# State space stage: TensorE spreads dt of unit u+1 and dtu of unit u+2 as one pair

**Profiler page.** How to read it: one execution, slowest core, us unless ns; L and a number is a source line. 1 busy time by engine, 2 the same in 40 slices (tenths; PEclk the granted TensorE clock), 3 DMA queues, 4 the chain that set the end, 5 groups by cost and what they waited for, 6 DMA issues and landing times. The chain is left out here.

```text
span 2634.2 us, 26813 instructions
## 1 busy us (share of the span) xinstructions
PE 2348.7 (89%) x9474; PEld 1014.0 (38%) x9474; DVE 1706.3 (65%) x1330; ACT 1057.0 (40%) x1203; POOL 1286.8 (49%) x546
## 2 busy tenths in 40 slices
PE   7987899878998789987768889999988899999998
PEld 3432343322433224332222245454431355555554
DVE  4799999999989999999995635554543411111111
ACT  3445554454544545445432434454432221111211
POOL 0689999999999999999982000000001200000000
PEclk9988999999999999999996699999995899999999
DMA  3211112211122111221112142322413021010110
GB/s 96 47 33 41 32 41 50 56 41 32 41 50 56 41 33 41 48 57 40 32 33 61 48 95 49 88 64 56 95 26 100 2 61 48 25 48 24 38 33 12
DMA packets 43314, 126.06 MB, mean 48 GB/s; under 512 B 11240, under 2 KB 12200, under 8 KB 42792
## 3 DMA queue, kind: packets, MB, share of 16 engines
q1 hardware_dynamic: 43176, 124.32, 19.1%
HBM read 32.99 MB, written 9.50 MB: 16 GB/s over the span
## 5 line engine op out<-in xcount | busy, mean ns | idle before, releaser
L704 POOL TENSOR_TENSOR hc<-hst,bc 128x1024 f32<-128x1024 f32 x384 | 908.6, 2386 | 114.4 <-DVE hst L641 108.4
L641 DVE TENSOR_TENSOR_SCAN hst<-pda,dbu 128x1024 f32<-128x1024 f32 x384 | 875.3, 2280 | 7.7 <-DVE dbu L632 7.5
L495 ACT ACTIVATE pda<-pda,a_neg 128x1024 f32<-128x1024 f32 x384 | 416.1, 1086 | 436.9 <-PE pda L328 433.7
L632 DVE TENSOR_TENSOR dbu<-pdtu,bc 128x1024 f32<-128x1024 f32 x384 | 461.8, 1203 | 57.7 <-PE pdtu L315 57.5
L328 PE MATMUL pda<-pdt,sel 128*128 128x512 f32 x768 | 290.1, 460 | 112.4 <-DVE hst L641 111.3
L315 PE MATMUL pdtu<-pdu,sel 128*128 128x512 f32 x768 | 312.3, 489 | 62.1 <-DVE dbu L632 60.0
L356 PE MATMUL py<-hc,ssum 128*32 128x256 f32 x3072 | 348.5, 526 | 17.2 <-POOL hc L704 16.6
L1672 DVE SCALAR_TENSOR_TENSOR termA<-pA,b,gA 128x1024 f32<-128x1024 f32 x16 | 20.6, 1285 | 462.7 <-PE pB L1537 462.7
L1579 ACT ACTIVATE hid<-ph,b 128x1024 f32<-128x1024 f32 x96 | 107.0, 1114 | 450.8 <-PE ph L1521 450.8
L328 PEld LDWEIGHTS pda<-pdt,sel 128*128 128x128 f32 x768 | 118.9, 195 | 369.6 <-DVE hst L641 273.2
L302 PE MATMUL pz<-xy,wbc 128*128 (+1 forms) x480 | 223.4, 553 | 6.1 <-issue 1.9
(11 more groups left out here) (209 smaller groups left out, 2575.7 us busy)
## 6 DMA issues: line engine op xcount, KB each, us to landing
pdt<-tH SPq DMA_DIRECT2D x48, 256.0 KB, 3.6
pdt<-tL SPq DMA_DIRECT2D x48, 256.0 KB, 4.3
pdu<-spW SPq DMA_DIRECT2D x48, 256.0 KB, 3.7
pdu<-spL SPq DMA_DIRECT2D x48, 256.0 KB, 4.3
stack<-hi SPq DMA_DIRECT2D x64, 128.0 KB, 2.4
stack<-lo SPq DMA_DIRECT2D x64, 128.0 KB, 2.4
gA<-gates_scratch SPq DMA_DIRECT2D x16, 512.0 KB, 4.4
udup<-xy SPq DMA_DIRECT2D x24, 256.0 KB, 4.6
```

The lines of the kernel that those rows point to most:

```text
L495: nc.scalar.activation(pda[u % 2][:], pda[u % 2][:], ACT.Exp, scale=a_neg[:, g:g + 1]).then_inc(decay_done, 1)
L632: nc.vector.tensor_tensor(dbu[u % 3][:], pdtu[:], bc[:, k, 0, :], ALU.mult).then_inc(dbu_done, 1)
L641: nc.vector.tensor_tensor_scan(o(hst[u % NH_ST]), o(pda[u % 2]), o(dbu[u % 3]), 0.0, ALU.mult, ALU.add).then_inc(scan_done, 1)
L704: nc.gpsimd.tensor_tensor(hc[u % N_HC][:], hst[u % NH_ST][:], bc[:, k, 1, :], ALU.mult).then_inc(hc_done, 1)
```

**Old kernel.**

- time, median of 3 (lowest to highest): 2630.47 us (2625.73 to 2634.18)
- profiled execution, its own time / its span: 2636.03 us / 2634.2 us
- mean granted TensorE clock: 0.943
- busy share of the span: PE, DVE, ACT, POOL: 89%, 65%, 40%, 49%
- dbu product on DVE, 384 of them: 1203 ns each
- scan on DVE, 384 of them: 2280 ns each
- decay on ACT, 384 of them: 1086 ns each
- DVE busy from 1140 to 1340 us: 199.05 of 200 us
- DVE busy from 740 to 840 us: 91.57 of 100 us

**Reference program.**

```python
def step(h, inp):
    dtt, ut, bt, ct = inp
    dA = jnp.exp(dtt[..., None] * A)
    h = h * dA + (dtt * ut)[..., None] * bt[:, :, None, :]
    y = jnp.einsum('bkdn,bkn->bkd', h, ct)
    return (h, y)
...
dt = jax.nn.softplus(dts + dt_projs_bias)
_, ys = jax.lax.scan(step, h0, (dt_l, u_l, B_l, C_l))
```

**Change tried.** In a step, TensorE used to spread dtu of unit u+1 first, then do sums and the first job slot, then spread dt of unit u+1, then do the second job slot. The spread of dtu waited for dbu of unit u, the spread of dt for the scan of unit u-1. Now the step begins with sums and the first job slot; then it waits for dbu of unit u+1, spreads dt of unit u+1 and dtu of unit u+2 one right after the other, and does the second job slot. The dtu of unit 1 is spread before the first step.

```diff
             broadcast_dtu(0, 0)
             broadcast_dt(0, 0)
+            pe.wait_ge(dbu_done, ONE + 1)
+            broadcast_dtu(0, 1)
...
             def step(img, u, has_next, b, v):
-                more = u + 1 < BU or has_next
-                after = (img, u + 1) if u + 1 < BU else (img + 1, 0)
-                if more:
-                    broadcast_dtu(*after)
                 sums_in(b, v)
                 jobs_in(img, 2 * u, has_next)
-                if more:
-                    broadcast_dt(*after)
+                if u + 1 < BU or has_next:
+                    pe.wait_ge(dbu_done, ONE + img * BU + u + 2)
+                    broadcast_dt(*((img, u + 1) if u + 1 < BU else (img + 1, 0)))
+                if u + 2 < BU or has_next:
+                    broadcast_dtu(*((img, u + 2) if u + 2 < BU else (img + 1, u + 2 - BU)))
                 jobs_in(img, 2 * u + 1, has_next)
```

**Predicted.** The prediction took VectorE to bound the scan stage. It summed +23 us of late softplus chains and -9 us of recovered waits to about +13 us over 2630.47 us, giving 2643 us, range 2616 to 2662.

**Effect.** Change in run time: +0.48%.

The changed kernel took 2634.85 us (median of 20 executions, 2628.43 to 2654.52), the kernel before 2624.84 us (20 executions, 2606.88 to 2636.86). The ratio is 1.0048, 95% interval 1.003 to 1.0066: slower by about 12.6 us. The forecast was 2643 us, +13 us over the 2630.47 us then known.

A forecast was written before the change was run, and what follows sets the result against it.

The forecast's parts named there:

- What bounds the stage: Scan stage: VectorE busy 199.05 of 200 us, 3.3 us per undisturbed unit, so only its waits saved or added count.
- dt's later start is harmless in an undisturbed unit: ScalarE's decay: dt now waits for a dbu product (1.20 us), yet the decay is still in time where undisturbed.
- The softplus chain goes late: ScalarE at each softplus: z piece later by one spread and one piece, about 1 us for each of 23, 23 us.
- Less waiting for dtu: VectorE's pdtu waits in job stretches, 37 us: second job piece now stands behind dtu, about 8 to 10 us back.
- dt's wait and the slot's place: Costs at ScalarE: dt waits for a dbu product (1.20 us); second job slot moves behind two spreads (0.73 us each).
- The way to the other side: Softplus chain absorbs the delay, moved slot recovers most of 37 us of VectorE waits: about 2610 us; chance of faster 0.2.

**Why the prediction was right, and which terms were off.**

**The main cause.** The change costs 0.48% because it makes ScalarE's softplus work late against VectorE, once per half block of 16 units. With ScalarE's exponent cut to 64 of 1024 columns, which shortens that chain by 0.80 us per softplus and moves no operation (the exponent of the other columns is left out, so the result is another one), the changed kernel took 2624.19 us, a ratio of 1.0000 (0.9975 to 1.0025), where with the full exponent it is 1.0048 (1.003 to 1.0066). The same cut on the kernel before gave 1.0012 (0.9992 to 1.0031). With that chain shortened the pair has no cost that the intervals show.

**What bounds the stage: right.** The prediction said that VectorE's product and scan, 3.3 us a unit, set the pace, so that only VectorE's waits count. The waits account for the stage in the two traces: late scans rose by 16.8 us, late products fell by 6.3 us, together +10.5 us, and the stage's last scans started 11.1 us later.

**dt's later start is harmless in an undisturbed unit: right.** In the changed kernel such a decay starts at 627.37 us and ends at 628.46 us, and its scan starts at 629.78 us, when VectorE is through with the product ahead of it (from 628.67 us on). The decay was 1.3 us early:

```profile
627.37 1.09 ACT L496 ACTIVATE pda<-pda,a_neg 128x1024 f32<-128x1024 f32 x1 [2.22 <-PE pda L328]
...
629.78 2.28 DVE L642 TENSOR_TENSOR_SCAN hst<-pda,dbu 128x1024 f32<-128x1024 f32 x1
```

**The softplus chain goes late: right, at a little over half of the size.** The prediction charged 1 us to each of 23 softpluses, 23 us. At the first two units of the half blocks, which that term stands for, late scans rose by 12.7 us (0.55 us for each of 23). They rose by another 4.1 us at other units, mostly the eighth, where ScalarE splits dt; for these the prediction had no term. That makes 16.8 us in all. The delay itself was estimated well: against VectorE's work the copies of `z` came 0.9 us later (median of 22; 1.67 us, the largest, ahead of unit 241), about the 1 us expected. But the chain had slack that was not subtracted: at unit 241 of the kernel before, the decay ended at 919.34 us and the scan began at 919.79 us. And where the kernel before was already late, as at unit 161 by 0.80 us, the change added next to nothing (0.82 us after).

The chain's six operations beside its decays (0.60, 0.59, 1.06, 1.07, 1.06 and 1.15 us in the timelines) take 5.5 us of ScalarE per half block. The Trainium skill, in "ScalarE: Activation LUTs", section "What ACT_TABLE_LOAD costs", has 186 ns plus 0.833 ns per element for an operation with immediate scale and bias; the exponent has a number as its scale and no bias tensor. The traces agree within 3% at 1024 columns (1063 ns, against an estimate of 1039) and within 8% at 64 (258 ns, against 239).

**Less waiting for dtu: its sign is that of the traces, its size is not shown.** 8 to 10 us were expected back; in the two traces the late products fell by 6.3 us. But shortening the exponent in the kernel before, with TensorE's order untouched, gave a trace with 7.4 us less of them, and on the short exponent the pair took off only 0.8 us (33.3 to 32.5 us). The waits of the second job piece for ScalarE's copy did vanish (13.7 us to 0.2 us), and dtu no longer stands behind that piece. But some stretches of TensorE got worse. At unit 104 VectorE waited 4.70 us for dtu, against 2.03 us before at the same unit, because TensorE, with nothing to wait for that the profile shows, stood still for 1.93 us in the sums ahead of the pair, and was granted half its clock (1.2 of 2.4 GHz) behind that:

```profile
440.24 0.64 PE L356 MATMUL py<-hc,ssum 128*32 128x256 f32 x1 [1.93 <-issue]
...
441.96 1.22 PE L328 MATMUL pda<-pdt,sel 128*128 128x512 f32 x2
...
444.24 1.23 DVE L633 TENSOR_TENSOR dbu<-pdtu,bc 128x1024 f32<-128x1024 f32 x1 [4.70 <-PE pdtu L315]
```

The same stretch by windows, of the changed kernel (busy us of PE, PEld, DVE, ACT and POOL with instructions, then the granted clock, DMA share and GB/s):

```profile
437.00:441.00 4.00, 1.82 (x17) 0.81 (x18) 2.54 (x2) 0.00 (x0) 4.00 (x2) 0.90 0.03 6
441.00:450.00 9.00, 9.00 (x28) 4.82 (x32) 4.33 (x3) 3.61 (x4) 5.13 (x3) 0.50 0.01 3
```

and of the kernel before, where TensorE was busy for 2.98 of the 4 us:

```profile
437.00:441.00 4.00, 2.98 (x21) 1.01 (x20) 2.24 (x3) 0.91 (x1) 4.00 (x3) 1.00 0.04 10
441.00:450.00 9.00, 8.68 (x35) 3.29 (x34) 6.96 (x5) 4.24 (x6) 6.63 (x3) 1.00 0.01 3
```

This comes back 96 units later, one turn of the kernel's loop over the images. The stop above falls into the scan of unit 102. In the changed kernel TensorE stands still again during the scan of unit 198, and VectorE waits 4.07 us at unit 200:

```profile
774.19 0.40 PE L356 MATMUL py<-hc,ssum 128*32 128x256 f32 x1 [2.12 <-issue]
```

Stops of 1.3 to 2.3 us at these two places are in the traces of all five kernels that spread dtu a unit further ahead; the three with the old order have none of that length. At units 104 and 200 together the products are 8.9 us late in the changed kernel and 5.2 us in the one before. So the change brought a second, smaller cost that the prediction did not have, and it took back part of the gain.

**The sum.** Its terms, 23 less 9 us, make +14 us; the prediction wrote about +13. By the traces the cost was 6.2 us too high and the gain 2.7 us too high. These errors have opposite signs, so the close sum (+13 forecast, +12.6 by the ratio, +10.0 by the medians) is in part luck.

**Which half of the edit does it.** With dt's wait for the dbu product taken away and all else as changed, the kernel took 2626.16 us, 1.0005 (0.9985 to 1.0026) of the one before: the wait carries the cost. With the second job slot put ahead of dtu again and the wait kept it took 2681.51 us, 1.0214: the slot's place behind the pair is what keeps the wait's cost small. At the scan of the second unit of the half blocks the lateness was 6.2 us before and 17.1 us after, 10.2 us with the wait taken away and 14.8 us with the slot put back. Of the two things that the prediction named, dt's wait and the slot's place, the wait makes the larger part of the chain's delay: without it the copies of `z` come 0.3 us later than before, with it 0.9 us.

**The way to the other side** that the prediction named, a faster kernel at 2610 us if the chain absorbed the delay, did not come. With the exponent cut to 64 columns, where the chain did absorb most of the delay, the time was that of the kernel before, and not 15 us less.

**What stays open.** Shortening the exponent in the kernel before removed 5.7 us of late scans from its trace and no time that its interval of 0.2% either way can show. Executions of one kernel spread over up to 33 us here, and behind the stage the two profiled ones differed by 8 us with the same instructions. A term of 5 us cannot be read from these medians, and late products differ by 7.4 us between two traces with the same order on TensorE. Late operations do not account for all times either: with the job slot put ahead of dtu they add up to 38 us more than in the kernel before, and the ratio to 56 us. Why TensorE stands still during the scans of units 102 and 198 was not tried. A shift of ScalarE's softplus operations by one unit, with and without the pair, cost 0.9% and 1.0%, more than twice what its late operations add up to; it shows that the chain moves with its place (the late scans went from the second unit to the third), and does not size it.

**What to carry to other kernels.**

When an instruction gets a later wait, ask of the engine that it feeds not whether an ordinary turn has slack, but whether the turn with the most extra work between two deadlines has it; here the first two units of each half block of 16 made 12.7 of the 16.8 us. Charge such a turn only for what passes its slack, and look whether a turn that is already late gets later at all; at unit 161 it did not. To test such a cause, shorten one operation in place rather than move the chain: the move made a new collision.

**What the runs showed of the hardware.**

A spread of dtu directly behind one of dt starts 0.56 us after it; before, the sums started 0.65 to 0.67 us after the spread of dtu, with an idle 0.37 us ahead of their weight loads. The mean of the dtu spreads' matmuls fell from 489 to 417 ns, and TensorE's busy time over the whole span from 2348.7 to 2279.0 us, with the same 9474 matmuls. The weights of the second spread load while the first runs:

```profile
626.61 0.73 PE L328 MATMUL pda<-pdt,sel 128*128 128x512 f32 x2 [1.01 <-DVE dbu L633]
626.95 0.42 PEld L315 LDWEIGHTS pdtu<-pdu,sel 128*128 128x128 f32 x2
627.17 0.63 PE L315 MATMUL pdtu<-pdu,sel 128*128 128x512 f32 x2
```

The Trainium skill, in "TensorE: Matmul & The Clock Gate", section "Step-by-step: what each phase is for", says that TensorE pulls weight loads ahead of running matmuls; these rows agree, with the load at 626.95 us inside the matmuls of 626.61 us. The 70 us less of busy TensorE brought no time here, where VectorE sets the pace.
